# A stage-three feed-forward chunk interleaved with the first batch of stage four, and the meeting moved behind it

## The diff under test

The last chunk's steps and the first part of stage four's first batch are written into one order on each engine. The first batch's normalisation starts inside the step before (chunk 6), between two parts of DVE's work. The meeting follows the first batch's `mix`. Buffers of stage four are laid out anew so that none that is written before the meeting lies on one of stage three that is still used (not shown). The constants of POOL come behind the meeting, and DVE waits for them there.

```diff
 SyncE
             load4(0, 0)
+            sp.wait_ge(pre_pe, now(6, 2 * B - 1, 1))
+            load4(0, 1)
...
-            load4(0, 1)
 GpSimd
-            pre_pool(B - 1, 1)
-            for r in range(2):
-                ffn_pool(B - 1, r)
-            meet(pool, 3)
+            pre_pool(B - 1, 1, lambda: first_pool(0, 0))
...
+            for r in range(2):
+                ffn_pool(B - 1, r)
             pool.wait_ge(w5_in, W5_IN)
-            first_pool(0, 0)
             scan_pool_1(0, 0)
             first_pool(0, 1)
             scan_pool_2(0, 0)
+            meet(pool, 3)
+            pool.iota(x_token.bitcast(I32), [[P, TILES]], base=0, channel_multiplier=1).then_inc(const6, 1)
...
 ScalarE
-            step_act(B - 1, 1, ahead=False)
-            meet(act, 3)
...
-            first_act(0, 0)
+            ffn_act(B - 1, 1, 0, 1)
+            act.wait_ge(w5_in, W5_IN)
+            router_act()
+            ffn_act(B - 1, 1, 1, 2)
+            turned_first_act(0, 0)
+            ffn_act(B - 1, 1, 2, 3)
+            padded_act(0, 0)
+            ffn_act(B - 1, 1, 3, HT)
+            gated_act(0, 0)
             scan_act_1(0, 0)
             scan_act_2(0, 0)
             steps_act(0, 0)
+            rates_act()
             decay_act(0, 0)
+            meet(act, 3)
 VectorE
+                def rest():
                     ffn_dve(i, r, 4, 5)
                     pre_dve_3(*nxt)
+                if first:
+                    first_dve(0, 0, rest)
+                else:
+                    rest()
+                ffn_dve(i, r, 5, HT)
+                pre_dve_4(*nxt)
                 out_dve(i, r)
...
-            step_dve(B - 1, 0)
-            step_dve(B - 1, 1, ahead=False)
-            meet(dve, 3)
+            step_dve(B - 1, 0, first=True)
...
-            first_dve(0, 0)
-            dve.wait_ge(const6, E + 4)
+            ffn_dve(B - 1, 1, 0, HT)
             conv_dve(0, 0)
+            out_dve(B - 1, 1)
             scan_dve(0, 0)
             first_dve(0, 1)
             states_dve(0, 0)
             gate_dve(0, 0)
             mix_dve(0, 0)
+            meet(dve, 3)
+            dve.wait_ge(const6, E + 4)
 TensorE
-            step_pe(B - 1, 1, ahead=False)
-            meet(pe, 3)
...
-            first_pe(0, 0)
+            ffn_up(B - 1, 1, 0, 1)
+            pe.wait_ge(w5_in, W5_IN)
+            router_pe()
+            ffn_up(B - 1, 1, 1, 2)
+            pe.wait_ge(prep5_act, 1)
+            turn_first_pe(0, 0)
+            ffn_up(B - 1, 1, 2, 3)
+            inner_pe(0, 0)
+            ffn_up(B - 1, 1, 3, HT)
+            ffn_down(B - 1, 1, 0, TPC)
+            gates_pe(0, 0)
             scan_pe_1(0, 0)
             scan_pe_2(0, 0)
             mix_pe(0, 0)
+            meet(pe, 3)
```

More of the change, by code:

```diff
@@ L244, in build_program @@
         assert o - ST * D <= R3
-        norm_a = take(ST * D)
+        first_at = o
         T_a = take(KD * S)
         gate, mixed, z, ct, dt = (kn(take(KD * S), KD) for _ in range(5))
-        xpad = kn(take(KD * (S + 2)), KD)
+        assert o <= whole[1]
+        norm_b = tiles(take(ST * D))
+        stats_b = take(ST * 6).rearrange("p (j s) -> p j s", s=6)
+        mom_b = take(ST * 2).rearrange("p (j s) -> p j s", s=2)
+        var_b, rstd_b = take(ST), take(ST)
+        assert o <= whole[1] + 2 * TPC * D
+        o = whole[1] + 2 * TPC * D
         x2 = tiles(take(ST * D))
-        l, v, state, decay = kn(norm_a, KD), kn(T_a, KD), dt, z
-        norm_a, T_a = tiles(norm_a), kn(T_a, KD)
-        norm_b, x3 = (tiles(take(ST * D)) for _ in range(2))
+        x3 = tiles(take(ST * D))
         T_b = kn(take(KD * S), KD)
         gl = kn(take(2 * KD * S), 2 * KD)
+        norm_a = take(ST * D)
+        xpad = kn(take(KD * (S + 2)), KD)
         stats5 = take(ST * 6).rearrange("p (j s) -> p j s", s=6)
@@ L259, in build_program @@
         var5, rstd5 = take(ST), take(ST)
-        stats_b = take(ST * 6).rearrange("p (j s) -> p j s", s=6)
-        mom_b = take(ST * 2).rearrange("p (j s) -> p j s", s=2)
-        var_b, rstd_b = take(ST), take(ST)
+        l, v, state, decay = kn(norm_a, KD), kn(T_a, KD), dt, z
+        norm_a, T_a = tiles(norm_a), kn(T_a, KD)
         empty = fp(ZEROS, TPC * ROW).rearrange("p (j n) -> p j n", n=ROW)
@@ L700, in _ @@
             pool.sem_inc(pool_ffn, 1)
+            pool.sem_inc(pool_a, 4)
+            pool.sem_inc(pool_f, 1)
+            pool.sem_inc(pool_b, 4)
+            pool.sem_inc(x3_out, 32)
             wide = lambda v: v.unsqueeze(1).to_broadcast([P, TPC, D])
@@ L704, in power, with pre_pool @@
                 pool.tensor_tensor(out_[:, 0:TPC], in_[:, 0:TPC], half[:, 0:TPC], ALU.pow).then_inc(done, 1)
-            def pre_pool(i, r):
+            def pre_pool(i, r, beside=None):
                 n = 2 * i + r
@@ L715, in pre_pool @@
                     power(pool_pre, rstd, var)
+                    if k == 4 and beside:
+                        beside()
             def ffn_pool(i, r):
@@ L813, in step4_pool @@
                 second_pool_2(i, r)
+            pre_pool(B - 1, 1, lambda: first_pool(0, 0))
+            pool.memset(xpad[:, :, 0:1], 0.0).then_inc(prep5, 1)
+            pool.memset(xpad[:, :, S + 1:S + 2], 0.0).then_inc(prep5, 1)
+            for r in range(2):
+                ffn_pool(B - 1, r)
             pool.wait_ge(w5_in, W5_IN)
-            first_pool(0, 0)
             scan_pool_1(0, 0)
@@ L819, in _ @@
             scan_pool_2(0, 0)
+            meet(pool, 3)
+            pool.iota(x_token.bitcast(I32), [[P, TILES]], base=0, channel_multiplier=1).then_inc(const6, 1)
+            pool.memset(ones6, 1.0).then_inc(const6, 1)
+            pool.memset(carry, 0.0).then_inc(const6, 1)
+            for e in range(E):
+                pool.memset(rev[:, :, e], float(E - e)).then_inc(const6, 1)
+            pool.wait_ge(const6, E + 3)
+            pool.affine_select(out=below, in_=ones6, compare_op=ALU.is_gt, fill=0.0, base=0,
+                               pattern=[[1, P]], channel_multiplier=-1).then_inc(const6, 1)
             for i in range(B // 2 - 1):
@@ L1032, in ffn_act, with step_act @@
                     act.activation(sg[m % 2], bank(4 + 2 * (m % 2)), ACT.Silu, scale=1.0 / 127.0).then_inc(act_silu, 1)
-            def step_act(i, r, ahead=True):
+            def step_act(i, r):
                 order = ((pre_act_1, 0, 3), (pre_act_2, 3, 4), (pre_act_3, 4, 5), (pre_act_4, 5, HT), (pre_act_5, HT, HT))
                 for part, a, z in order:
-                    if ahead:
-                        part(i + r, 1 - r)
+                    part(i + r, 1 - r)
                     ffn_act(i, r, a, z)
@@ L1052, in _, with router_act, rates_act @@
             step_act(B - 1, 0)
-            step_act(B - 1, 1, ahead=False)
-            meet(act, 3)
[L1057 to L1063, removed]
+            def router_act():
+                act.wait_ge(prep5_pe, 1)
+                act.activation(rt_wT, bank(0)[:, 0:KD * E].rearrange("p (k e) -> p k e", e=E), ACT.Copy).then_inc(prep5_act, 1)
+            def rates_act():
+                act.activation(a_neg, a_neg, ACT.Exp).then_inc(prep5_act, 1)
+                act.wait_ge(prep5_act, 2)
+                act.activation(a_neg, a_neg, ACT.Copy, scale=-1.0).then_inc(prep5_act, 1)
+                act.wait_ge(prep5_act, 3)
             act.sem_inc(act_a, 15)
@@ L1066, in _, with turned_first_act @@
             flat2 = lambda a: a.rearrange("p k n -> p (k n)")
-            def first_act(i, r):
+            def turned_first_act(i, r):
                 n = 2 * i + r
@@ L1072, in first_act, with padded_act @@
                 act.activation(T_a[:, 1], bank(2, 2), ACT.Identity, scale=ln1g[:, 1:2], bias=ln1b[:, 1:2]).then_inc(act_a, 1)
+            def padded_act(i, r):
+                n = 2 * i + r
                 act.wait_ge(prep5, 2)
@@ L1076, in first_act, with gated_act @@
                     act.activation(xpad[:, k, 1:S + 1], bank(2 * k, 2), ACT.Identity, bias=in_b[:, k:k + 1]).then_inc(act_a, 1)
+            def gated_act(i, r):
+                n = 2 * i + r
                 for k in range(KD):
@@ L1079, in first_act @@
                     act.activation(gate[:, k], bank(2 * k, 2), ACT.Sigmoid, bias=in_b[:, 2 + k:3 + k]).then_inc(act_a, 1)
+            def first_act(i, r):
+                turned_first_act(i, r)
+                padded_act(i, r)
+                gated_act(i, r)
             def scan_act_1(i, r):
@@ L1415, in scaled_normal, with normal @@
                 then(last)
-            def normal(then, src, dst, got, v, st, mo, va, rs, tiles_, before_last=None):
+            def normal(then, src, dst, got, v, st, mo, va, rs, tiles_, before_last=None, beside=None):
                 for j in range(tiles_):
@@ L1426, in normal @@
                 then(dve.tensor_scalar(va[:, 0:tiles_], mo[:, 0:tiles_, 1], LN_EPS, None, ALU.add))
+                if beside:
+                    beside()
                 dve.wait_ge(got, v)
@@ L1487, in out_dve, with first_dve, step_dve @@
```

(47 more changed lines are left out.)

## The program it belongs to

```python
x = _layernorm(x + _L0_attn_ref(x, ...), axis=-1)
x = _layernorm(x + _L0_ffn_ref(x, w_gate, w_up, w_down), axis=-1)      # end of stage three
x = _layernorm(x + _L1_attn_ref(x, ...), axis=-1)                      # stage four
...
def _L0_ffn_ref(x, w_gate, w_up, w_down):
    h = jax.nn.silu(gate) * up
    return jnp.einsum('bsh,dh->bsd', h, wd)
...
def _L1_attn_ref(...):
    nx = _layernorm(x, ln1_g, ln1_b)
    x_proj, gate = jnp.split(nx @ in_W + in_b, 2, axis=-1)
    mixed = conv(x_proj)                        # three taps along the sequence
    dt = jax.nn.softplus(mixed @ dt_W + dt_b)
    bt = jnp.tanh(mixed @ b_W + b_b)
    ct = jnp.tanh(mixed @ c_W + c_b)
    # state = exp(dt * a) * state + dt * bt * mixed;  y = (ct * state + d_skip * mixed) * sigmoid(gate)
    x2 = x + y @ out_W + out_b
```

## Baseline

| What | us |
|---|---|
| Median of 3 runs | 2242.69 (2242.14 to 2243.28) |
| The profiled execution, its own time | 2242.32 |
| Span of the profiled execution | 2240.6 |
| PE busy (share of the span) | 1842.3 (82%) |
| DVE busy | 1416.0 (63%) |
| ACT busy | 1115.9 (50%) |
| Engines released by the meeting behind stage three, at | 1476.37 |
| Last of POOL's constants (line 746) behind that meeting ends, at | 1477.97 |
| Sixteen transposes of two chunks in stage three (line 1943, at 1297.66) | 1.97 |

### One profiled run, no edit

How to read it: one execution, slowest core, us unless ns; L and a number is a source line. 1 busy time by engine, 2 the same in 40 slices (tenths; PEclk the granted TensorE clock), 3 DMA queues, 4 the chain that set the end, 5 groups by cost and what they waited for, 6 DMA issues and landing times.

```text
span 2240.6 us, 29565 instructions
## 1 busy us (share of the span) xinstructions
PE 1842.3 (82%) x8787; PEld 1069.2 (48%) x8787; DVE 1416.0 (63%) x2541; ACT 1115.9 (50%) x1620; POOL 312.2 (14%) x224
## 2 busy tenths in 40 slices
PE   7975799999999999997699999964879795639883
PEld 5641355555555555454455565432464644425551
DVE  4875688888888888884466777534475546311113
ACT  3545799999999999995211111112424141111113
POOL 0000000000000000000111112002322535322232
PEclk9985899999999999998699999976989798859997
DMA  4653321211111211111511010000010201033345
GB/s 127 173 145 94 95 67 57 63 63 62 63 61 64 65 61 61 63 50 47 180 29 47 9 47 22 26 29 0 19 38 19 77 14 57 12 108 95 95 99 164
DMA packets 184125, 149.47 MB, mean 67 GB/s; under 512 B 89416, under 2 KB 155840, under 8 KB 184069
## 3 DMA queue, kind: packets, MB, share of 16 engines
q1 hardware_dynamic: 175716, 140.15, 20.4%
q0 software_dynamic: 7680, 8.56, 2.0%
q10 hardware_dynamic: 672, 0.07, 0.0%
HBM read 94.44 MB, written 54.44 MB: 66 GB/s over the span
## 4 chain that ended last, share of the span: by engine, by line
PE 40%; issue 24%; DVE 16%; ACT 9%; POOL 5%; SPq 4%; DMA 1%; DVEq 1%; POOLq 0%; ACTq 0%
PE banks L1883 8%; PE banks L2198 5%; PE banks L1828 5%; DVE arena L1343 4%; PE banks L1841 4%; PE banks L2058 4%; ACT arena L953 3%; PE banks L1863 3%; DVE arena L1359 3%; PE banks L2204 2%; DVE arena L1431 2%; ACT arena L932 1%; PE banks L1852 1%; PE banks L2096 1%; POOL x_by_expert L757 1%
## 5 line engine op out<-in xcount | busy, mean ns | idle before, releaser
L1343 DVE SCALAR_TENSOR_TENSOR arena<-arena,banks 128x1024 f32<-128x1024 f32 x256 | 310.1, 1219 | 69.8 <-ACT arena L953 59.1
L1359 DVE CUSTOM_DVE_ANT_0 arena<-arena,banks 128x1024 f32<-128x1024 f32 x256 | 306.9, 1219 | 24.1 <-PE banks L1883 8.6
L967 ACT ACTIVATE arena<-arena 128x1024 f32<-128x1024 f32 x256 | 291.9, 1144 | 21.5 <-DVE arena L1359 19.7
L953 ACT ACTIVATE arena<-banks 128x1024 f32<-128x1024 f32 x256 | 261.5, 1028 | 51.0 <-PE banks L1863 37.6
L1883 PE MATMUL banks<-arena 128*128 128x512 bf16 x1024 | 259.3, 384 | 22.2 <-DVE arena L1359 12.1
L1828 PEld LDWEIGHTS banks<-arena 128*128 128x128 f32 x2048 | 231.8, 141 | 91.0 <-issue 64.6
L1828 PE MATMUL banks<-arena 128*128 128x128 f32 x2048 | 270.8, 275 | 3.5 <-ACT arena L932 1.3
L2058 PE MATMUL banks<-arena 128*128 128x512 f32 x448 | 212.1, 635 | 23.9 <-ACT arena L1072 9.6
L1863 PE MATMUL banks<-arena 128*128 128x512 bf16 x512 | 161.0, 398 | 45.3 <-DVE arena L1343 23.6
L932 ACT ACTIVATE arena<-banks 128x512 f32<-128x512 f32 x336 | 191.6, 600 | 12.5 <-PE banks L1828 12.5
L1991 PE MATMUL banks<-arena 128*128 128x512 f32 x384 | 172.3, 600 | 3.5 <-ACT arena L1025 3.5
(11 more groups left out here) (227 smaller groups left out, 2525.2 us busy)
## 6 DMA issues: line engine op xcount, KB each, us to landing
arena<-in_L_attn_x SPq DMA_DIRECT2D x16, 512.0 KB, 4.9
arena<-q_planes SPq DMA_DIRECT2D x64, 128.0 KB
arena<-k_planes SPq DMA_DIRECT2D x64, 128.0 KB
q_planes<-arena SPq DMA_DIRECT2D x16, 384.0 KB, 2.9
k_planes<-arena SPq DMA_DIRECT2D x16, 384.0 KB, 4.4
arena<-q_planes SPq DMA_DIRECT2D x32, 192.0 KB
arena<-k_planes SPq DMA_DIRECT2D x32, 192.0 KB
arena<-fq_planes SPq DMA_DIRECT2D x96, 48.0 KB
```

The lines of the kernel that those rows point to most:

```text
L953: act.activation(sn[u % 2], bank(2 * (u % 2), 2), ACT.Sin, scale=SIN_SCALE).then_inc(sin_made, 1)
L967: act.activation(logits[:, u, :], logits[:, u, :], ACT.Exp, scale=-1.0, bias=nmax[:, u:u + 1], accum_out=rsum[:, u:u + 1]).then_inc(exp_ma ...
L1343: dve.scalar_tensor_tensor(out=logits[:, u, :], in0=sn[u % 2], scalar=10.0, in1=bank(2 * (u % 2), 2), op0=ALU.add, op1=ALU.mult).then_inc( ...
L1359: dve.tensor_tensor_reduce(out=logits[:, u, :], in0=logits[:, u, :], in1=bank(2 * (u % 2), 2), scale=1.0, scalar=3.0e38, op0=ALU.add, op1= ...
```

## Measured

The edit saved 0.83% of the run time.

The changed kernel takes 2223.41 us (median of 4 runs, 2222.9 to 2227.33), the kernel before 2242.53 us beside it. The ratio is 0.9917 with a 95% interval of 0.9901 to 0.9933, so 15.0 to 22.2 us are gained. The profiled execution took 2223.14 us; its span is 2221.4 us and TensorE's mean granted clock 0.923, against 0.917 before.

What follows compares the result with a forecast made beforehand. One serial chain through PE was taken to bound the kernel at the seam: 72.0 us less 49.0 us of work, 3.6 us for the insertion and 1.4 us for the meeting gains 18 us, so 2224.5 us, range 2219.5 to 2230.5 us.

Steps and rivals of the forecast that it cites:

- PE's work without the gap: From the last chunk's up projections to the fourth input projection: the same PE work without idle time takes 49.0 us, not 72.0.
- The transposes at the full clock: First batch's transposes on PE: 1.97 us instead of 3.67 us, since PE comes to them without an idle stretch.
- The insertion of the normalisation into the chunk before: DVE in chunk 6: two short steps fill its wait for POOL, a third follows; the next step starts late, 3.6 us lost.
- The later meeting: Behind the moved meeting: DVE waits 1.6 us for POOL's constants, plus the meeting; PE has other projections, so 1.4 us lost.
- The way to the other side: Last chunk: PE waits about 4 us at each of six up projections, eating the gain, ending at 2250 us; slower 0.02.
- The sum: Whole kernel: 72.0 - 49.0 - 3.6 leaves 19.4 us; less 1.4 us for the meeting, net gain 18 us.
- the scan moved as a whole: The scan after the fourth input projection: it keeps its order and moves as a whole.

## Review

### Why the prediction was right

The main cause of the 19.1 us gained is that TensorE's idle time between the last feed-forward chunk and the first batch's projections is filled. In the kernel before, 72.0 us passed from the start of the chunk's up projections (1434.54) until ACT took the fourth input projection (1506.55). Beside a wait of 1.4 us ahead of the down projections, which both kernels have, PE stood for 20.0 us of them: 17.6 us up to the transposes, the 0.4 us of the router included, and 2.4 us for ACT. In the changed kernel the same work takes 48.8 us (1440.64 to 1489.48), with that wait of 1.4 us alone. The rest of the 23.2 us, some 3 us, is clock. With the normalisation early but the chunk alone and the meeting behind it, the kernel took 2238.7 us against 2242.2 us before: the early normalisation gives only 3.5 us. With the interleaving kept and the meeting put back ahead of the scan's projections, it took 2223.5 us: how far back the meeting stands beyond that gave 4.1 us up to the batch's mix (its output projection), and nothing that shows at the end.

- **PE's work without the gap, forecast as 49.0 us:** 48.8 us measured. The step held.
- **The transposes at the full clock, forecast as 1.97 us for 3.67 us:** 1.91 us measured, at a granted clock of 1.00 (2.4 GHz) between two up projections. Before, after 8.30 us of idle time, the granted clock there was 0.50 (1.2 GHz), and with the chunk alone again they took 3.68 us, at 0.50. The four projections up to ACT's row took 14.1 us for 15.4 us before, where the granted clock over the first 5.2 us was 0.72. Together some 3 us of the gain are clock. The Trainium skill, page "TensorE: Matmul & The Clock Gate", part 1 on the clock gate, says that "the default state is throttled, and activity releases the throttle"; these rows agree.
- **The insertion of the normalisation into the chunk before, forecast to cost 3.6 us:** the term was mis-sized by 0.9 us. DVE's next step came 3.4 us late, nearly as forecast. But the delay was counted on DVE alone: PE then waited twice, 1.61 and 1.74 us, and its granted clock over the down projections that follow was 0.82. They took 12.88 us instead of 10.63 us, of which the 1.16 us that PE had waited behind them before took up a part. The up projections of the last chunk started 4.5 us late. With the normalisation moved into the last chunk the down projections took 10.63 us and these 4.5 us came back up to the mix; of that 1.1 us are left in the medians at the end (2222.27 us), within the spread of the runs.
- **The later meeting, forecast to cost 1.4 us:** in the trace DVE waits 1.49 us behind the meeting for POOL's constants, and PE waits 2.57 us for DVE ahead of the next scan's projections. The meeting itself adds nothing to PE's wait behind the mix, which is 2.53 us in both kernels. From the mix to those projections both traces take 35.5 to 35.6 us all the same, since the mix and the transposes behind it took 10.6 us in the changed kernel's trace and 13.3 us before. With the constants made earlier DVE's wait fell to 0.22 us, but the kernel took 2223.76 us. What this term is worth at the end was not shown.
- **The way to the other side, PE waiting about 4 us at each of the six up projections:** it did not happen. Nothing of the sort stands ahead of the rows of the up projections, except for the 1.11 us in front of the first, which was there before too.
- **The sum:** counted from a row ahead of the change, 4.5 us are lost up to the last chunk's up projections, 23.2 us are gained from there to the fourth input projection, and from there to the mix both kernels take 53.8 us, so the scan moved as a whole, as forecast. That makes 18.6 us at the mix. The small errors of the terms, 0.9 us too little for the insertion and up to 1.4 us too much for the meeting, lie within the interval of 15.0 to 22.2 us and cancel in part. That the medians differ by 19.1 us, so near to the 18 us forecast, is in part luck: between the two traces another 1.6 us were lost ahead of that row and 2.1 us gained behind the mix, neither of them forecast.

### What to carry to other kernels

At a seam between two stages, take the time from the last matmul before it to the first one behind it that has no wait, subtract the work that PE does in it, and add what the low clock behind the gap costs: that is an estimate of the most that interleaving can give there. Here it was 20.0 us of idle time and some 3 us of clock. Then price what the new order delays ahead of the seam, with the clock of the matmuls behind each new wait. A change of a few microseconds on the way is read at the next fixed row of the trace, since it may not be seen in the total: here 4.1 us that one variant lost at the mix, and most of 4.5 us that another gained there, did not show in the total.

### What the runs showed of the hardware

Two short waits moved the clock where it was not expected: after 1.61 and 1.74 us of waiting, with 2.17 us of matmuls between them, PE's granted clock over the next 12.9 us was 0.82, while without them, with the normalisation in the last chunk, it was 1.00. One wait of 1.4 us ahead of the last chunk's down projections did not: they took 10.63 us, as at the full clock.

The clock behind a long wait came back at different times. After the same 33.26 us of idle time, the same 32 matmuls of the mix took 8.68, 9.95 and 10.00 us in the traces of three kernels that differ ahead of the wait (the changed one, the one with the constants earlier, the one with the normalisation in the last chunk), and the 16 transposes behind them 1.94, 3.60 and 3.59 us. The Trainium skill, page "TensorE: Matmul & The Clock Gate", part 1, calls the number of slow matmuls run-variable in one and the same kernel; these rows fit that and do not test it, since each kernel has one trace.

Such differences add up. Behind the first mix the kernel before, the changed one and its four variants have the same 1648 matmuls, which kept PE busy for 496.5 to 505.5 us in the six traces, and the stretch to the end of the span lasted 673.7 to 684.1 us. The unchanged kernel took from 2239.02 to 2245.97 us in 13 runs, a spread of 7 us, in which a local gain of 4.5 us can be lost. Its six slowest runs have a mean granted clock of 0.917, its two fastest 0.920 and 0.922. That the clock makes up all of that spread was not shown.
